# Four-pass transformer kernel: weight staging in two halves on two DMA queues, and another layout of the scratch between passes

### What does this kernel compute?

```python
x = x + _layernorm(_L0_attn_ref(_layernorm(x), wq, wk, wv, wo, biases))  # linear causal attention, no softmax
x = x + _layernorm(_L0_ffn_ref(_layernorm(x), W_r, W_k, W_v, mu_r, mu_k)) # sigmoid(xr Wr) * (relu(xk Wk)^2 Wv)
x = x + _layernorm(_L1_attn_ref(_layernorm(x), Wqkv, Wout))   # rope, softmax in blocks of 256
x = x + _layernorm(_L1_ffn_ref(_layernorm(x), w_gate, w_up, w_down))      # int32 weights / 127, silu(gate) * up
```

### What does the change do?

`load_weights` splits a chunk whose columns exceed the staging tile into parts of the tile's width, and sends every second load by GpSimd's queue in place of SyncE's. The single staging tiles of passes 3 and 4 become two tiles of 1536 columns, the halves of the former. So the 24 chunks of 3072 columns become 48 half chunks; chunks of 1024 columns stay whole. In all four passes the loads now alternate between the two queues. The three scratch tensors become [128, 32768], so that a partition reads and writes 16 KB in one piece where it had four rows of 4 KB; the first load (`x_in`) and the last store (`y`) stay as they were.

```diff
+    if x_dram.shape[0] == 128:
+        em.dma("sp", lambda e: e.dma_start(
+            xs[:], x_dram[:, s * TPS * D:(s + 1) * TPS * D]),
+            inc=f"ld{s % 2}", mark=f"{tag}_xld", waits=w)
+    else:
...
+    if x_out.shape[0] == 128:
+        em.dma("pool", lambda e: e.dma_start(
+            x_out[:, s * TPS * D:(s + 1) * TPS * D], xs[:]),
+            inc=f"st{s % 2}", mark=f"{tag}_store", waits=[f"{tag}_add"])
+    else:
...
 def load_weights(em, wstage, dsts, srcs, tag, scale=None):
     n = 0
+    sw = wstage[0].shape[1]
+    nst = len(wstage)
     for wi, (wsb, wd) in enumerate(zip(dsts, srcs)):
         ncw = wd.shape[0] // 128
         cols = wd.shape[1]
+        nparts = (cols + sw - 1) // sw
         for c in range(ncw):
...
+            for pp in range(nparts):
+                w0 = pp * sw
+                w1 = min(cols, w0 + sw)
+                st = wstage[n % nst]
+                prev = f"{tag}_cast{n - nst}" if n >= nst else None
+                em.dma("sp" if n % 2 == 0 else "pool",
+                       lambda e, st=st, wd=wd, c=c, w0=w0, w1=w1:
+                       e.dma_start(st[:, 0:w1 - w0],
+                                   wd[c * 128:(c + 1) * 128, w0:w1]),
+                       inc=f"{tag}_wp{n % nst}",
+                       waits=[prev] if prev else (),
+                       mark=f"{tag}_wl{n}")
...
-    wstage = [outb[:, 0:W3]]
+    wstage = [outb[:, 0:W3 // 2], outb[:, W3 // 2:W3]]
...
-    wstage = [hact.bitcast(I32)[:, 0:HID]]
+    wstage = [hact.bitcast(I32)[:, 0:HID // 2],
+              hact.bitcast(I32)[:, HID // 2:HID]]
...
-    mids = [nc.dram_tensor(f"xmid{k}", [TOK, D], F32, kind="Internal").ap()
+    mids = [nc.dram_tensor(f"xmid{k}", [128, TOK * D // 128], F32,
+                           kind="Internal").ap()
```

More of the change, by code:

```diff
@@ L236, in stripe_prologue @@
         w.append(x_extra_wait)
[L237 to L241, removed]
+    if x_dram.shape[0] == 128:
[3 more added lines that the diff above has]
+    else:
+        em.dma("sp", lambda e: e.dma_start(
+            xs.rearrange("p (t d) -> p t d", t=TPS),
+            x_dram[s * STRIPE:(s + 1) * STRIPE, :]
+            .rearrange("(t p) d -> p t d", p=128)),
+            inc=f"ld{s % 2}", mark=f"{tag}_xld", waits=w)
     tiles = [xs[:, t * D:(t + 1) * D] for t in range(TPS)]
@@ L294, in ln_post_add @@
           waits=[f"{tag}_lnapp"], mark=f"{tag}_add")
[L295 to L299, removed]
+    if x_out.shape[0] == 128:
[3 more added lines that the diff above has]
+    else:
+        em.dma("pool", lambda e: e.dma_start(
+            x_out[s * STRIPE:(s + 1) * STRIPE, :]
+            .rearrange("(t p) d -> p t d", p=128),
+            xs.rearrange("p (t d) -> p t d", t=TPS)),
+            inc=f"st{s % 2}", mark=f"{tag}_store", waits=[f"{tag}_add"])
 def load_weights(em, wstage, dsts, srcs, tag, scale=None):
     n = 0
+    sw = wstage[0].shape[1]
+    nst = len(wstage)
     for wi, (wsb, wd) in enumerate(zip(dsts, srcs)):
@@ L306, in load_weights @@
         cols = wd.shape[1]
+        nparts = (cols + sw - 1) // sw
         for c in range(ncw):
[L308 to L321, removed]
+            for pp in range(nparts):
[10 more added lines that the diff above has]
+                       mark=f"{tag}_wl{n}")
+                kw = {} if scale is None else {"scale": scale}
+                em.op("act", lambda e, wsb=wsb, st=st, c=c, cols=cols,
+                      w0=w0, w1=w1, kw=kw:
+                      e.activation(wsb[:, c * cols + w0:c * cols + w1],
+                                   st[:, 0:w1 - w0], AF.Copy, **kw),
+                      waits=[f"{tag}_wl{n}"], mark=f"{tag}_cast{n}")
+                n += 1
+            em.marks[f"{tag}_w{wi}c{c}"] = em.marks[f"{tag}_cast{n - 1}"]
         em.marks[f"{tag}_w{wi}"] = em.marks[f"{tag}_cast{n - 1}"]
@@ L1138, in build_pass_l1ffn @@
         em.marks[f"{tag}_lnfree"] = em.marks[f"{tag}t{TPS - 1}_lnp"]
[L1139 to L1144, removed]
+        if x_out.shape[0] == 128:
+            em.dma("pool", lambda e, xs=xs, s=s: e.dma_start(
+                x_out[:, s * TPS * D:(s + 1) * TPS * D], xs[:]),
+                inc=f"st{s % 2}", mark=f"{tag}_store",
+                waits=[f"{tag}t{TPS - 1}_ap0", f"{tag}t{TPS - 1}_ap1"])
+        else:
+            em.dma("pool", lambda e, xs=xs, s=s: e.dma_start(
+                x_out[s * STRIPE:(s + 1) * STRIPE, :]
+                .rearrange("(t p) d -> p t d", p=128),
+                xs.rearrange("p (t d) -> p t d", t=TPS)),
+                inc=f"st{s % 2}", mark=f"{tag}_store",
+                waits=[f"{tag}t{TPS - 1}_ap0", f"{tag}t{TPS - 1}_ap1"])
 def _host_prep(inputs):
```

### What did one profiled run look like?

The page is one execution under the profiler, slowest core; times in us unless marked ns, Lnnn a source line. Parts: engine busy times, 40 slices in busy tenths (PEclk is TensorE's granted clock), DMA queues, the critical chain, the costliest instruction groups (busy, mean ns, idle before and its releaser), DMA issues.

```text
span 7009.7 us, 50103 instructions; the slowest of 8 cores (6990.1 to 7009.7 us)
## 1 busy us (share of the span) xinstructions
PE 2936.2 (42%) x14576; PEld 1409.9 (20%) x14816; DVE 2023.3 (29%) x4783; ACT 1868.5 (27%) x2515; POOL 24.1 (0%) x36
## 2 busy tenths in 40 slices
PE   2555555523453222222233241313200776666667
PEld 1333232211121111111111120101100333332223
DVE  1333333324445222323222323232200222222222
ACT  3222222222222233333333434343422011111110
POOL 0000000000000000000000000000000000000000
PEclk9777777766776665656566565656555888887888
DMA  4000000021100200000000000000033000000000
GB/s 127 25 25 25 25 25 25 31 90 48 47 26 36 97 31 1 24 24 0 24 1 24 0 24 0 24 0 24 0 132 107 24 1 25 24 24 24 24 24 13
DMA packets 51774, 223.87 MB, mean 32 GB/s; under 512 B 3632, under 2 KB 3760, under 8 KB 48432
## 3 DMA queue, kind: packets, MB, share of 16 engines
q1 hardware_dynamic: 34608, 153.54, 6.4%
q0 software_dynamic: 16896, 67.11, 2.6%
HBM read 153.53 MB, written 67.11 MB: 31 GB/s over the span
## 4 chain that ended last, share of the span: by engine, by line
PE 39%; DVE 22%; ACT 17%; DMA 10%; issue 7%; DVEq 3%; ACTq 2%; SPq 0%; POOLq 0%; POOL 0%
PE p_pd L1098 6%; PE p_pg L1056 5%; PE p_pg L1066 5%; PE p_pj L786 3%; DVEq L110 3%; DVE p_li_st L169 3%; ACT p_outb L887 2%; ACT p_outb L856 2%; PE p_pj L699 2%; PE p_pj L1000 2%; DMA p_x<-xmid 2%; DVE p_lo_st L169 2%; ACT p_pt L932 2%; PE p_pj L516 2%; PE p_po L947 2%
## 5 line engine op out<-in xcount | busy, mean ns | idle before, releaser
L265 PE MATMUL p_ptr<-c_ident,p_xn 128*128 128x128 bf16 x768 | 97.1, 307 | 1452.7 <-ACT p_xn L248 1384.3
L248 ACT ACTIVATE p_xn<-p_x,p_li_nb,p_li_rs 128x1024 bf16<-128x1024 f32 x128 | 158.6, 1239 | 1336.0 <-DVE p_li_nb L182 1328.0
L1098 PE MATMUL p_pd<-p_wd,p_hact 128*128 128x512 bf16 x1504 | 388.0, 421 | 172.6 <-DVE p_x L1132 162.4
L169 DVE BATCH_NORM_STATS2 p_li_st<-p_x 128x6 f32<-128x512 f32 x256 | 177.7, 694 | 838.1 <-DMA p_x<-xmid 715.1
L1056 PE MATMUL p_pg<-p_xnT,p_wg 128*128 128x512 bf16 x1504 | 371.2, 388 | 14.7 <-ACT p_xnT L274 13.5
L265 PEld LDWEIGHTS p_ptr<-c_ident,p_xn 128*128 128x128 bf16 x768 | 74.3, 137 | 1480.5 <-issue 1480.5
L918 PE MATMUL p_spa<-p_qrot,p_kze 128*128 128x256 bf16 x128 | 38.1, 397 | 794.3 <-DVE p_kzo L897 794.3
L947 PE MATMUL p_po<-p_pt,p_vst 128*128 128x256 bf16 x512 | 126.6, 400 | 575.1 <-DVE p_pt L936 575.1
L1066 PE MATMUL p_pg<-p_xnT,p_wu 128*128 128x512 bf16 x1504 | 362.4, 381 | 1.7
L1085 DVE TENSOR_TENSOR p_hact<-p_pg,p_sl 128x512 bf16<-128x512 f32 x192 | 132.8, 692 | 634.2 <-PE p_pg L1066 634.2
L1077 ACT ACTIVATE p_sl<-p_pg 128x512 f32<-128x512 f32 x192 | 114.7, 597 | 553.2 <-PE p_pg L1056 553.2
(11 more groups left out here) (142 smaller groups left out, 5117.1 us busy)
## 6 DMA issues: line engine op xcount, KB each, us to landing
xmid<-p_x POOLq DMA_DIRECT2D x24, 2048.0 KB, 8.3
p_x<-xmid SPq DMA_DIRECT2D x24, 2048.0 KB, 7.8
p_x<-x_in SPq DMA_DIRECT2D x8, 2048.0 KB, 8.2
y<-p_x POOLq DMA_DIRECT2D x8, 2048.0 KB, 7.6
p_outb<-l1a_wqkvT SPq DMA_DIRECT2D x8, 1536.0 KB, 6.7
p_hact<-l1f_wgT SPq DMA_DIRECT2D x8, 1536.0 KB, 6.7
p_hact<-l1f_wuT SPq DMA_DIRECT2D x8, 1536.0 KB, 6.5
p_hact<-l1f_wdT SPq DMA_DIRECT2D x24, 512.0 KB, 3.5
```

Of the source, the lines that this page charges most:

```text
L169: em.op("dve", lambda e, t=t, hh=hh: e.bn_stats(ln.st[:, t * 12 + hh * 6:t * 12 + hh * 6 + 6], src_tiles[t][:, hh * 512:hh * 512 + 512]), ...
L248: em.op("act", lambda e, t=t, bi=bi: e.activation(sc.xn[:, t * D:(t + 1) * D], xs[:, t * D:(t + 1) * D], AF.Identity, bias=sc.ln[bi].nb[:, ...
L265: em.op("pe", lambda e, t=t, c=c, pb=pb: e.transpose(pb[:, c * 128:(c + 1) * 128], sc.xn[:, t * D + c * 128:t * D + c * 128 + 128], ident) ...
L1098: e.matmul(bank[:], hact[:, hc * 512 + t * 128:hc * 512 + t * 128 + 128], wd[:, hc * D + eh * 512:hc * D + eh * 512 + 512], start=(hc == 0 ...
```

### How long did it take before?

| what | value |
|---|---|
| two runs | 7014.93 and 7133.98 us (median 7074.46 us) |
| the profiled execution's own time | 7011.26 us |
| its span, slowest core (all: 6990.1 to 7009.7 us) | 7009.7 us |
| busy share PE, DVE, ACT | 42%, 29%, 27% |
| GpSimd (it issues the stores) | 24.1 us in 36 instructions |
| weight load of pass 4, from 5128.5 to 5391 us | PE 0.0 us busy, ACT 67.43 us, DMA share 0.40, 142 GB/s |
| mean granted TensorE clock of the cores | 0.685 to 0.688 |

### What was expected?

The prediction took the weight load, with TensorE idle and transfers waiting for casts in passes 3 and 4, as the bound. Gains of 59 and 78 us less 30 us took 7012 us to 6900 us, between 6840 and 6960.

### Did it help?

The edit saved 1.7% of the run time.

The changed kernel takes 0.9826 of the time before, with a 95% interval of 0.981 to 0.9841. 0.9826 of 7012 us is 6890 us, 122 us less (111 to 133 us by the interval).

A forecast was written before the change was run, and what follows sets the result against it.

The forecast's parts named there:

- The sum: Whole kernel: 59 + 78 - 30 = about 107 us off 7012 us, so 6900 us; chance 0.57 for within 2%.
- The small chunks: Weight loads of passes 3 and 4: 32 chunks of 1024 columns go from 4.61 to 2.78 us, 59 us gained.
- The half chunks: Weight loads of passes 3 and 4: 24 chunks of 3072 columns go from 9.85 to 6.6 us, 78 us gained.
- The cost of the second queue: All 136 weight loads: GpSimd's 0.67 us instruction stretches every second one, about 45 us lost unless hidden; 30 us in the sum.
- The layout: Scratch between passes: the new layout should give little, judged from a 6.7 us load and an 8.3 us store.
- The rival: Weight loads on GpSimd's queue take 8.3 us whatever their size: 7170 us; chance 0.03 for slower by over 2%.

### Why was the prediction right?

**The main cause.** Passes 3 and 4 loaded their weights through one staging tile, so that transfer and cast took turns while TensorE stood still; with a second tile, the transfer into one tile runs while the other is filled or cast. With two tiles alone, all loads on SyncE's queue and the old scratch layout, the stretch from pass 3's last store to pass 4's first one fell from 468.3 to 372.6 us, and the one a pass earlier from 455.7 to 417.9 us; with the full change they came to 379.6 and 418.1 us. The second queue alone made the kernel slower (ratio 1.004, 1.0021 to 1.006), the layout alone left these two stretches at 465.1 and 454.8 us and the time near that of before (7005.4 and 7013.0 us beside 7008.0 to 7030.9), and halves through one tile took 7077.9 us. So neither the queue, nor the layout, nor the smaller pieces are the gain.

**The sum.** The forecast was 59 us gained on the 32 chunks of 1024 columns and 78 us on the 24 of 3072 columns, less 30 us lost to the second queue: 107 us off 7012 us, so 6900 us, with a gain of less than 2% the likeliest. The ratio of 0.9826 gives 6890 us, 122 us off (111 to 133). By the stores of the eight cores, 37.6 us were gained ahead of pass 3's first store and 88.7 us ahead of pass 4's, and about 4 us lost in pass 1.

**The small chunks.** They should have gone from 4.61 to 2.78 us each, the price that pass 1 paid with two tiles, 59 us in all. From cast to cast, in the median of the cores, they went from 4.79 to 3.05 us in pass 4 and from 4.85 to 3.16 us in pass 3, 24 x 1.74 + 8 x 1.69 = 55 us. (The last ones run beside the first load of x and are off the path; the first 21 of pass 4 took 2.87 us each.) With the loads on SyncE's queue alone they took 2.73 and 2.90 us, which would be 65 us. So the price of 2.78 us, read on SyncE's queue from another pass of the same kernel in which the same transfer already had two tiles, was good to 5%.

**The half chunks.** The forecast was 3.3 us a half, 6.6 us a chunk in place of 9.85 us, 78 us in all. It took a half's transfer as 4.2 us alone and 4.9 us with a second one under way; they landed in 4.2 to 4.4 us and 4.5 to 5.3 us. With the loads on SyncE alone a chunk took 6.37 us in pass 4 and 6.38 us in pass 3 against 9.65 and 9.56 us: 16 x 3.28 + 8 x 3.18 = 78 us. With both queues it took 7.09 and 7.12 us, which leaves 60 us. The term was right for the tiles, and the 18 us between are a cost of the second queue.

**The cost of the second queue.** The forecast took the mean length of GpSimd's instructions (24.1 us in 36, four of them short MEMSETs and the rest stores of 0.74 us), 0.67 us, as what each second load would take longer, between none and 45 us in all, and put 30 us into the sum. The size was right, the reason was not: GpSimd's own DMA instruction (0.53 us) begins together with the transfer and lies within its landing. What stands between the cast and the transfer is 0.11 us of drain and 0.51 to 0.54 us of issue ahead of that instruction. With one tile and two queues the chain shows it: GpSimd's load begins 0.72 us after the cast, SyncE's 0.07 us after it, and the stretch from pass 3's last store to pass 4's first one, the head of pass 4, grew by 13.7 us. With the second queue in place of SyncE alone and everything else as in the change, the head of pass 4 is 13.6 us longer (379.6 against 366.0) and that of pass 3 4.3 us (418.1 against 413.8), some 18 of the forecast's 30 us: the chunks lose 28 us (18 us in those of 3072 columns, 10 us in those of 1024, the last of which run beside the load of x), and an earlier start of that load, told below, gives 11 us back. In the time of the whole kernel the second queue does not show: with all loads on SyncE's queue and the rest of the change kept the ratio was 0.9833 (0.9806 to 0.9859). Passes 1 and 2, for which the forecast had set 20 us, lost little. A chunk of pass 1 took 2.95 us from cast to cast with both queues, 2.77 us before and 2.78 us with the change on SyncE's queue alone; the time to pass 1's first store grew by 3.8 us (275.7 against 271.9, with cores up to 8 us apart), and that from pass 1's last store to pass 2's first did not change (194.1 and 194.0 us). The Trainium skill, page DMA: Bandwidth & Descriptors, section Issuing engines are not separate DMA queues, says that transfers started by several engines share the same 16 DMA engines and that spreading them saves only the time to issue. The runs here agree that nothing is gained by it, and they show a loss: two loads under way on SyncE's queue alone moved 222 GB/s in pass 4's load (core 6), both queues 204 GB/s (core 0).

**The layout.** The new layout of the scratch, 16 KB in one piece per partition where it had four rows of 4 KB, was said to give little, because a load of 1.5 MB in rows of 12 KB took 6.7 us and a store of 2 MB in rows of 4 KB 8.3 us. The conclusion held: with the layout alone the stripes of pass 3 stood 331.1 us apart on the slowest core, as before. The reason given for it is weak: it sets a load beside a store, and the 8.3 us were one core's (7.1 us on core 0). A little is there: in the profiled execution of each kernel with the new layout, one to three cores took 2312 us for the seven later stripes of pass 3, and no core took less than 2317 us with the old layout; the cores that end last had nothing of it. GpSimd's own instruction for a store fell from 0.74 to 0.53 us.

**The rival.** The way to a slower kernel that the prediction took most seriously was a load on GpSimd's queue that takes the 8.3 us of a 2 MB store whatever its size; that would have made 7170 us. Its loads of 768 KB landed in 5.0 us, and its loads of 512 KB in 3.9 us.

**What the sum left out.** The first load of x stands behind the weights on SyncE's queue. With every second weight load on GpSimd's queue it starts sooner, while the last three of the weights are still on their way or to come: from the last cast to the first store pass 4 took 186.0 us in place of 192.9 us and pass 3 327.2 us in place of 331.6 us (medians of the eight cores), 11 us gained; with all loads on SyncE's queue it is 191.8 and 330.7 us. With the chunks' 55 and 60 us that makes the 126 us gained ahead of the first stores of passes 3 and 4, and some 4 us were lost in pass 1. The load of x itself became longer: on core 0 it took 11.9 us in pass 4 where it took 8.5 us before.

On the same core the seven later stripes of pass 4 took 1420.0 us in place of 1409.8 us, 10 us given back, which leaves 112 us on the cores that end last; the spans of the slowest cores of the two profiled executions differ by 114.2 us. The change is not shown to be the reason. With the layout alone, cores 2, 3, 6 and 7 had 1416 to 1420 us too, and with the second queue alone and with halves through one tile, both with the old layout, some cores had 1417 to 1426 us. It comes by pairs of neighbouring cores: three of the four pairs in the profiled execution of the change, two with the layout alone, none before; another execution of the kernel before had such a pair, cores 4 and 5 with 7032.7 and 7032.5 us where the others took 6991.7 to 7014.1 us. What causes it stays open. Neither these 10 us nor the 11 us above were in the sum, and they cancel, so it is in part luck that the forecast came as near as it did.

### What carries over to other kernels?

Where a load and a cast go through one tile in turn and the tensor engine waits for them, cutting the tile in two is worth the cast and part of the transfer in each turn (here 3.3 of 9.65 us with one queue); find its price in a part of the kernel that already has two tiles, rather than from the engines' busy shares. Give both tiles to one queue first: a second issuing engine did not speed up the transfers, and brought its own issue time into every second turn (here 0.65 us). Splitting without the second tile loses (11.8 us a chunk in place of 9.85 us).

### What did the runs show of the hardware?

- Two loads on one queue run beside each other. A half chunk alone landed in 4.2 to 4.4 us; with a second one under way on SyncE's queue in 4.5 to 5.3 us in the median, and two were done, casts included, every 6.4 us, which two loads one after the other (8.4 us and more) could not be.
- With both queues in use on core 0, the 768 KB loads of pass 4 landed in 5.5 us on SyncE's queue and in 5.0 us on GpSimd's, the 512 KB ones in 4.5 and 3.9 us; with all on SyncE's the 512 KB loads landed in 4.2 us on core 6. GpSimd's loads land no later, so its cost is in what stands ahead of the transfer, 0.65 us from the start of its drain to the start of the transfer; whether the load beside it also loses is not shown.
- GpSimd's instruction for a 2 MB store took 0.74 us with four pieces of 4 KB per partition and 0.53 us with one of 16 KB, while the landing changed less than cores of one execution differ: the medians of the cores for the store to the scratch were 7.0 to 8.3 us with the rows of 4 KB and 6.5 to 7.6 us with the layout alone, those of the load from it 7.8 to 8.4 and 7.2 to 8.7 us.
- The same seven stripes of pass 4 took 1409 us on some pairs of neighbouring cores and 1416 to 1427 us on others, at a granted clock of 0.82 to 0.83 in either. On core 0 the median landing of the store to `y` was 7.0 us before and 8.0 us in the execution with the longer stripes; on core 3, with 1409.2 us, it stayed at 7.0 us.
